# Start-up gaps, a reordered first product and an earlier split of two weight blocks in a mixing and FFN kernel

## What was changed

- The filler matmuls get chosen widths; three small ones on constants run before the first data, one is added before the bias matmul, and the two behind the bias broadcast are gone.
- The DMA that writes the bias rows to DRAM is issued by SyncE instead of ScalarE, and ScalarE places both mixing matrices one after the other.
- att_spread is computed on GpSimd instead of VectorE, and GpSimd makes B11's low part in four quarters instead of two halves.
- In the first pair the first product runs its twelve head matmuls (376 columns) first and then its twelve tails (136 + 136 columns, with the side columns), and only the tails wait for the side's low part.
- B12's low part lies in T2's high place. T1 is split directly after T3, at the start of the second pair; T2's high part is taken after the last product with B12.
- In the second pair VectorE sums the mix for pair 3 first of all; ScalarE places it before the fourth routing result.

```diff
@@ -296,6 +296,9 @@
                         sp.wait_ge(out_stored[k][s], 8 * (p - k))
                     sp.dma_start(out_sb[k][s][:, :], x_rows[p, s, :, :]).then_inc(res_in[k][s], 16)
 
+            sp.wait_ge(bias_ready, 1)
+            sp.dma_start(bias_dram.rearrange("s (b c) -> b s c", b=B),
+                         bias_rows[:, :].rearrange("b (s c) -> b s c", s=2)).then_inc(bias_out, 16)
             sp.wait_ge(bias_out, 16)
             for m in range(2):
                 load_x(1, m)
@@ -346,13 +349,25 @@
             for m in range(2):
                 nc.gpsimd.memset(mix_w[m][:, :], 0.0).then_inc(zeros_set, 1)
 
+            pool.wait_ge(pick_set, 5)
+            pool.wait_ge(att_step, 4)
+            nc.gpsimd.tensor_tensor(att_spread[:, :].rearrange("j (t k) -> j t k", k=K),
+                                    own_tile[:, :].unsqueeze(2).broadcast_to([P, NT, K]),
+                                    att_n[:, :].unsqueeze(1).broadcast_to([P, NT, K]), ALU.mult).then_inc(spread_set, 1)
+
             pool.wait_ge(a_in, 16)
             for n in range(WP):
                 nc.gpsimd.tensor_copy(w_hi[w_piece(B11, n)], w_raw[w_piece(T2, n)]).then_inc(w_hi_set[B11], 1)
-            for n in range(WP):
-                pool.wait_ge(w_hi_set[B11], n + 1)
-                nc.gpsimd.tensor_tensor(w_lo[w_piece(B11, n)], w_raw[w_piece(T2, n)],
-                                        w_hi[w_piece(B11, n)].bitcast(f32), ALU.subtract).then_inc(w_lo_set[B11], 1)
+
+            def quarter(blk, n):
+                at = blk * BLOCK + n * BANK
+                return slice(None), slice(at, at + BANK)
+
+            for n in range(HALF):
+                if n % (HALF // WP) == 0:
+                    pool.wait_ge(w_hi_set[B11], n // (HALF // WP) + 1)
+                nc.gpsimd.tensor_tensor(w_lo[quarter(B11, n)], w_raw[quarter(T2, n)],
+                                        w_hi[quarter(B11, n)].bitcast(f32), ALU.subtract).then_inc(w_lo_set[B11], 1)
 
             def add_to(blk, of, done):
 
@@ -402,7 +417,7 @@
                 add_to(T3, 1, t3_made)
 
             def second_pair():
-                pool.wait_ge(w_lo_set[B11], WP)
+                pool.wait_ge(w_lo_set[B11], HALF)
                 pool.wait_ge(neg_t3_set, WP)
                 add_to(T2, 0, t2_made)
                 pool.wait_ge(w_lo_set[B21], WP)
@@ -424,39 +439,42 @@
 
         @block.tensor
         def _(pe):
-            def keep_warm(times):
-
-                for _ in range(times):
-                    nc.tensor.matmul(pb[:, 0:BANK], hot[:, 0:P], hot[:, :], start=True, stop=True)
-
+            def keep_warm(*columns):
+
+                for n in columns:
+                    nc.tensor.matmul(pb[:, 0:n], hot[:, 0:P], hot[:, 0:n], start=True, stop=True)
+
+            zeros = nc.const_aps.tensor(0.0, (P, P))
+            for _ in range(3):
+                nc.tensor.matmul(pb[:, 0:P], zeros, zeros, start=True, stop=True)
             pe.wait_ge(hot_set, 1)
             pe.wait_ge(consts_set, 1)
-            keep_warm(2)
+            keep_warm(512, 512)
             pe.wait_ge(params_in, 16)
             nc.tensor.matmul(mlp_ps[1][:, 0:P], w0_sb, cond_t, start=True, stop=True).then_inc(mlp_mm, 1)
-            keep_warm(1)
+            keep_warm(512)
             pe.wait_ge(mlp_act, 1)
             nc.tensor.matmul(mlp_ps[0][:, 0:P], w1_sb, h1[:, :], start=True, stop=True).then_inc(mlp_mm, 1)
-            keep_warm(1)
+            keep_warm(512, 256)
             pe.wait_ge(mlp_act, 2)
             nc.tensor.matmul(mlp_ps[1][:, 0:K], h2[:, :], w2_sb, start=True, stop=True).then_inc(mlp_mm, 1)
-            keep_warm(3)
+            keep_warm(512, 512, 512, 512)
             pe.wait_ge(att_step, 4)
             pe.wait_ge(pick_set, 2)
             for m in range(2):
                 nc.tensor.matmul(att_bc[:, m * K:(m + 1) * K], pick_half[:, m * P:(m + 1) * P], att_n[:, :],
                                  start=True, stop=True).then_inc(att_bc_mm, 1)
             nc.tensor.transpose(mlp_ps[0][0:K, 0:B], att_n[:, :], ident[:, :]).then_inc(att_tr, 1)
+            keep_warm(512)
             pe.wait_ge(bk_in, 16)
             pe.wait_ge(att_t_ready, 1)
             nc.tensor.matmul(bias_ps, att_t[:, :], bk_sb[:, :], start=True, stop=True).then_inc(bias_mm, 1)
-            keep_warm(1)
+            keep_warm(512, 256)
             pe.wait_ge(bias_ready, 1)
             for b in range(2 * PAR):
                 mm = nc.tensor.matmul(bias_bc[:, b * C:(b + 1) * C], pick_row[:, b * P:(b + 1) * P], bias_rows[:, :],
                                       start=True, stop=True)
             mm.then_inc(bias_bc_mm, 1)
-            keep_warm(2)
 
             def mix_chunk(n, q, j):
 
@@ -515,18 +533,31 @@
                                           skip_group_check=True)
                 return mm
 
-            def plain_with_side(hi, lo, blk, to, j, half, begin):
+            def plain_splits(hi, lo, j, begin):
+
+                for n, (y, w) in enumerate(((hi, w_hi), (hi, w_lo), (lo, w_hi))):
+                    yield (y[:, j * P:(j + 1) * P], w, (begin and j == 0 and n == 0),
+                           (not begin and j == HALF - 1 and n == 2))
+
+            def plain_head(y, w, start, stop, blk, to, j):
+
+                at = blk * BLOCK + j * BANK
+                nc.tensor.matmul(to[:, LEAD:BANK], y, w[:, at:at + HEAD], start=start, stop=stop,
+                                 skip_group_check=True)
+
+            def plain_tail(y, w, start, stop, blk, to, j, half):
 
                 at = blk * BLOCK + j * BANK
                 side = SIDE0 + (half * HALF + j) * SD
-                for n, (y, w) in enumerate(((hi, w_hi), (hi, w_lo), (lo, w_hi))):
-                    start, stop = (begin and j == 0 and n == 0), (not begin and j == HALF - 1 and n == 2)
-                    nc.tensor.matmul(to[:, LEAD:BANK], y[:, j * P:(j + 1) * P], w[:, at:at + HEAD],
-                                     start=start, stop=stop, skip_group_check=True)
-                    tail = bass.AP(w[:, :].tensor, at + HEAD, [[WCOLS, P], [side - at - HEAD, 2], [1, SD]])
-                    mm = nc.tensor.matmul(to[:, BANK:BANK + 2 * SD].rearrange("p (a n) -> p a n", a=2),
-                                          y[:, j * P:(j + 1) * P], tail, start=start, stop=stop,
-                                          skip_group_check=True)
+                tail = bass.AP(w[:, :].tensor, at + HEAD, [[WCOLS, P], [side - at - HEAD, 2], [1, SD]])
+                return nc.tensor.matmul(to[:, BANK:BANK + 2 * SD].rearrange("p (a n) -> p a n", a=2), y, tail,
+                                        start=start, stop=stop, skip_group_check=True)
+
+            def plain_with_side(hi, lo, blk, to, j, half, begin):
+
+                for y, w, start, stop in plain_splits(hi, lo, j, begin):
+                    plain_head(y, w, start, stop, blk, to, j)
+                    mm = plain_tail(y, w, start, stop, blk, to, j, half)
                 return mm
 
             def plain_product(hi, lo, high_w, low_w, to, j, begin):
@@ -569,7 +600,7 @@
 
                 a11, a12, a22 = ((op_hi[o], op_lo[o]) for o in (A11, A12, A22))
                 a21 = (a21_hi, a21_lo)
-                b12 = (w_hi[w_block(T4)], w_hi[w_block(T1)])
+                b12 = (w_hi[w_block(T4)], w_hi[w_block(T2)])
                 b22 = (w_hi[w_block(B22)], w_lo[w_block(B22)])
 
                 def wait_low(done, j):
@@ -578,12 +609,18 @@
 
                 wait_operand(A11, p)
                 if first(p):
+                    for j in range(HALF):
+                        pe.wait_ge(w_lo_set[B11], j + 1)
+                        for y, w, start, stop in plain_splits(*a11, j, True):
+                            plain_head(y, w, start, stop, B11, pa, j)
                     pe.wait_ge(side_lo_set, 1)
+                    for j in range(HALF):
+                        for y, w, start, stop in plain_splits(*a11, j, True):
+                            plain_tail(y, w, start, stop, B11, pa, j, 0)
                 else:
                     pe.wait_ge(plain_out, 1)
-                for j in range(HALF):
-                    wait_low(w_lo_set[B11], j)
-                    plain_with_side(*a11, B11, pa, j, 0, True)
+                    for j in range(HALF):
+                        plain_with_side(*a11, B11, pa, j, 0, True)
                 pe.wait_ge(a21_hi_set, p + 1)
                 pe.wait_ge(a21_lo_set, p + 1)
                 if first(p):
@@ -781,16 +818,13 @@
             nc.scalar.copy(att_t[:, :], mlp_ps[0][0:K, 0:B]).then_inc(att_t_ready, 1)
             act.wait_ge(bias_mm, 1)
             nc.scalar.copy(bias_rows[:, :], bias_ps).then_inc(bias_ready, 1)
-            act.wait_ge(bias_ready, 1)
-            act.dma_start(bias_dram.rearrange("s (b c) -> b s c", b=B),
-                          bias_rows[:, :].rearrange("b (s c) -> b s c", s=2)).then_inc(bias_out, 16)
-            place_mix(0, 0)
+            for m in range(2):
```

(26 more changed lines are left out.)

## The program it belongs to

```python
h = gelu(cond @ W0 + b0); h = gelu(h @ W1 + b1)
att = softmax(h @ W2 + b2)                        # B x K
agg_w = einsum('bk,koi->boi', att, weight)
y = einsum('boi,bih->boh', agg_w, x) + (att @ bias_k)[:, :, None]
base = einsum('bsd,od->bso', y, base_W)           # 1024 x 1024
logits = einsum('bsd,ed->bse', y, router_W)
rw = top-2 of softmax(logits), normalised
mid = einsum('bsd,edr->bser', y, lora_A) * rw
return x + base + einsum('bser,erd->bsd', mid, lora_B) * 2
```

## The kernel as it stood

| | before |
|---|---|
| time, median of 3 | 967.26 us |
| time of the profiled execution | 968.04 us |
| its span | 966.3 us |
| PE busy | 954.1 us (99%) |
| DVE busy | 739.2 us (76%) |
| ACT busy | 236.8 us (25%) |
| POOL busy | 294.5 us (30%) |
| first matmul of the first large product | 20.80 us |
| last start-up load of a weight block (1 MB) | issued 7.34 us, landed 16.8 us later |
| x tiles of pair 1 | issued 21.83 and 22.68 us, landed 4.6 and 10.5 us later |
| bias rows to DRAM (ScalarE's queue) | issued 10.81 us, landed 9.6 us later |
| mix for pair 3 on DVE | from 82.99 us; the next piece of work begins at 87.11 us |
| low part of T1 on DVE (two halves) | from 95.85 us, 2.35 us |
| DVE idle before 63.98 us | 3.61 us |

### Profiler output for the unedited kernel

The page is one execution under the profiler, slowest core; times in us unless marked ns, Lnnn a source line. Parts: engine busy times, 40 slices in busy tenths (PEclk is TensorE's granted clock), DMA queues, the critical chain, the costliest instruction groups (busy, mean ns, idle before and its releaser), DMA issues.

```text
span 966.3 us, 17804 instructions
## 1 busy us (share of the span) xinstructions
PE 954.1 (99%) x5765; PEld 880.7 (91%) x5765; DVE 739.2 (76%) x1641; ACT 236.8 (25%) x541; POOL 294.5 (30%) x228
## 2 busy tenths in 40 slices
PE   8999899999999999999999999999999999999997
PEld 6998799999999999999999999999999999999996
DVE  5858878777778777778777778777788777787774
ACT  5435122222122222222222222222222222222210
POOL 3002331233331333321333321333322333322331
PEclk9999999999999999999999999999999999999999
DMA  8766143332343332343333343323342323432311
GB/s 341 190 199 179 51 136 115 111 117 89 114 136 111 112 106 100 114 136 110 113 101 105 114 135 107 115 95 106 119 135 98 122 89 104 131 128 96 131 47 44
DMA packets 46693, 116.04 MB, mean 120 GB/s; under 512 B 20432, under 2 KB 20560, under 8 KB 45520
## 3 DMA queue, kind: packets, MB, share of 16 engines
q1 hardware_dynamic: 45824, 111.54, 34.6%
q0 software_dynamic: 576, 4.19, 2.2%
q10 hardware_dynamic: 272, 0.03, 0.0%
HBM read 77.97 MB, written 33.59 MB: 115 GB/s over the span
## 4 chain that ended last, share of the span: by engine, by line
PE 95%; DVE 3%; issue 1%; ACT 0%; POOL 0%; DVEq 0%; POOLq 0%; ACTq 0%
PE pc L499 17%; PE pb L510 13%; PE pa L510 12%; PE y_ps L471 11%; PE pb L513 9%; PE pa L513 9%; PE pd L499 8%; PE pc L554 4%; PE pd L554 4%; PE pc L536 1%; PE pa L524 1%; PE pd L536 1%; PE pb L524 1%; PE pd L544 1%; DVE w_lo L928 1%
## 5 line engine op out<-in xcount | busy, mean ns | idle before, releaser
L471 PE MATMUL y_ps<-mix_w,x_sb 128*128 128x128 f32 x1024 | 194.9, 276 | 0.1
L394 POOL TENSOR_TENSOR out_sb<-out_sb,u 128x512 f32<-128x512 f32 x90 | 127.8, 1449 | 202.2 <-DVE u L1109 202.2
L471 PEld LDWEIGHTS y_ps<-mix_w,x_sb 128*128 128x128 f32 x1024 | 168.6, 191 | 12.8 <-DVE ya L1014 0.5
L364 POOL TENSOR_TENSOR ya<-ya 128x512 f32<-128x512 f32 x30 | 40.4, 1345 | 384.6 <-DVE ya L1014 384.6
L1014 DVE TENSOR_TENSOR ya<-y_ps,bias_sb 128x512 f32<-128x512 f32 x128 | 87.7, 685 | 39.2 <-PE y_ps L471 35.7
L499 PE MATMUL pc<-w_hi,s_hi 128*128 128x512 f32 x240 | 99.1, 413 | 0.0
L510 PE MATMUL pa<-w_hi,a_hi 128*128 128x376 f32 x240 | 94.6, 394 | 0.7 <-ACT p L825 0.7
L499 PE MATMUL pc<-w_hi,s_lo 128*128 128x512 f32 x240 | 94.4, 393 | 0.0
L499 PE MATMUL pc<-w_lo,s_hi 128*128 128x512 f32 x240 | 93.8, 391 | 0.0
L810 ACT ACTIVATE exps<-logits,neg_max 128x8 f32<-128x8 f32 x64 | 19.3, 301 | 271.3 <-DVE neg_max L1031 271.3
L817 ACT ACTIVATE mid_hi<-pd 128x128 fp32r<-128x128 f32 x62 | 17.2, 278 | 276.1 <-PE pd L544 276.1
(11 more groups left out here) (214 smaller groups left out, 2554.7 us busy)
## 6 DMA issues: line engine op xcount, KB each, us to landing
x_sb<-in_x SPq DMA_DIRECT2D x64, 512.0 KB, 3.9
out_sb<-in_x SPq DMA_DIRECT2D x64, 512.0 KB, 4.3
out<-out_sb SPq DMA_DIRECT2D x64, 512.0 KB, 2.7
w_raw<-in_base_t SPq DMA_DIRECT2D x5, 1024.0 KB, 12.3
w_raw<-neg POOLq DMA_DIRECT2D x4, 1024.0 KB, 11.4
bias_sb<-bias_rows SPq DMA_DIRECT2D x62, 64.0 KB, 4.9
w_raw<-in_side SPq DMA_DIRECT2D x1, 544.0 KB, 8.7
lb_raw<-in_lora_b SPq DMA_DIRECT2D x1, 512.0 KB, 15.0
```

What stands on the lines that cost most here:

```text
L364: nc.gpsimd.tensor_tensor(y_block(0, 1), y_block(0, 1), y_block(0, 0), ALU.subtract).then_inc(s3_set, 1)
L394: nc.gpsimd.tensor_tensor(o, o, u2[:, :], ALU.add).then_inc(done, 1)
L471: mm = nc.tensor.matmul(y_ps[q % 2][:, j * P:(j + 1) * P], x_sb[m][:, c * P:(c + 1) * P], mix_w[m][:, :], start=True, stop=True)
```

## Forecast, written ahead of the run

TensorE was taken to bound the kernel, busy nearly throughout, so only gaps and slow stretches could be won. From 967.3 us, about 2 us net up front and 4.2 us around the second pair's end gave 961.0 us, range 957.8 to 963.8.

## On the chip

Run time stayed within half a per cent, down by 0.2%.

| | before | after |
|---|---|---|
| median of 20 executions | 967.39 us | 965.57 us |
| single executions | 966.67 to 968.49 us | 961.85 to 969.24 us |
| ratio after/before | | 0.998, 95% interval 0.997 to 0.9989 |
| the profiled execution | 968.04 us | 963.33 us |
| its span | 966.3 us | 961.5 us |

The change makes the kernel 0.2% faster, clear of the uncertainty. The second number to look at is the spread: the kernel before stays within 1.8 us, the changed one covers 7.4 us. Its twenty executions fall into two groups with nothing between: nine from 961.85 to 964.09 us and eleven from 965.36 to 969.24 us. The median lies at the lower edge of the long group, and the profiled execution belongs to the short one, so its trace alone would flatter the change.

The account below looks back on a forecast made before the run.

Parts of the forecast that it names:

- The second pair: Around the second pair's end, work moved out of VectorE's backlog removes TensorE's wait for u2 and its slow clock: about 4.2 us gained.
- The start: Up front, dropped fillers, faster mixing chunks and no wait for the side columns' low part: together 2 to 3.4 us gained.
- mixing chunks brought to speed by more filler: At the start, fuller filler may speed the eight mixing chunks that take 3.43 us: up to 1.5 us gained.
- What is given back: First pair: bias rows on SyncE's queue delay x loads about 3 us; TensorE can wait 1 to 2 us.
- the forecast's case for the other side: First pair: late x tiles stall TensorE 5 us or more, its clock falls, another 1.7 us; both gains eaten: 968 us.

## Review

### Why the prediction was wrong

The time was forecast at 961.0 us (957.8 to 963.8) and measured as 965.57 us. The direction, and the step that carries most of the gain, held; the sum failed at the start of the kernel.

**The main cause.** The change without its queue move is worth about 6.5 us (4.7 us in the second pair, 1.8 us at the start), and the move of the bias rows from ScalarE's DMA queue to SyncE's gives part of it back. With that move alone undone, the changed kernel took 960.99 us (959.35 to 962.16), against 963.18 us for the changed kernel in the same series, a cost of 2.2 us, and 965.57 us in the series of 20, which is 4.6 us more. On SyncE's queue the bias rows stand behind the 1 MB weight loads and land 13.6 us after their issue instead of 9.6, SyncE issues pair 1's x tiles only then, and the second tile lands at 36.4 us instead of 33.2, beside an accumulating DMA. TensorE waited 0.9 and 1.5 us for it in two traces. With the bias rows still on SyncE's queue, but the accumulating DMA kept back until the tile has landed, the wait went and the kernel took 960.54 us.

**What the traces add.** In each of the eight traces, take the time at which pair 1's last quarter begins (the first pd matmul, at about 46 us) from the time of that execution. The rest is 917.4 us in all six kernels with the second pair's part and 922.0 us in the two without. So the second pair's part is worth 4.6 us, and everything else that tells these executions apart has happened before 46 us. There the traces stand at 45.9 and 45.7 us for the changed kernel, 44.1 with the bias rows back on ScalarE's queue, 43.9 with the accumulating DMA kept back, 49.4 with the x tiles later still, and 46.1 for the kernel before. Single traces of one and the same start differ too, by up to 0.8 us: the kernel with the second pair's part alone stands at 45.3 us, and its start is that of the kernel before.

**The second pair: right, a little small.** The forecast took the mix for pair 3 and T1's low part out of VectorE's backlog, and let TensorE's wait of 2.4 us for u2 (a partial sum of the seven-product scheme, made by VectorE) and the slow clock behind it (1.7 us) go, about 4.2 us. With this part alone in the kernel before, the time was 962.77 us, 4.7 us less, and u2 came at 103.4 instead of 107.5 us. In the changed kernel's trace it came 3.7 us earlier, and the slices behind it had a granted clock of 1.00 instead of 0.72 and 0.71.

**The start: mis-sized.** The forecast was 2 to 3.4 us, of which up to 1.5 us from mixing chunks brought to speed by more filler. That did not happen: the eight first chunks took 3.5 to 3.7 us in four traces with the new filler and 3.0 to 3.6 us in three with the old one, and in a second trace of the changed kernel the granted clock was 0.50 (1.2 GHz) from 10 to 16 us, through nearly all of them. Without the queue's effect the start brought 962.77 - 960.99 = 1.8 us; its likely sources are the dropped fillers and the reordered first product, which begins at 18.6 to 19.4 us in five traces with the changed start and at 20.0 to 20.8 us in three without. On the clock, the Trainium skill says in "TensorE: Matmul & The Clock Gate", section "Part 1: The HAM clock gate", that it is set by how busy TensorE has been recently. The traces agree where the engine idles in front of a fall (2.4 us ahead of the slices at 0.72 and 0.71 in the kernel before); they also show that the fuller filler did not keep the clock up in this start.

**What is given back: the step that failed.** The forecast saw the queue, a delay of about 3 us (measured 2.6 us at the issue), and a wait of 1 to 2 us, and called the net a gain of about 2 us up front. Its own terms, 2 to 3.4 us less 1 to 2 us, give 0 to 2.4 us with a middle of 1.2. And it treated the wait as a fixed sum. It is a near tie between a transfer and its use, moved by DMA traffic, and it differs between executions: 0.9 and 1.5 us in the two traces. Where it was longer, the clock fell as well; that fall stood only in the forecast's case for the other side. With the x tiles issued 1.6 us later than in the second trace of the changed kernel, the wait was 3.2 us, the granted clock 0.71 and 0.72 in the two slices behind it, and the kernel took 967.4 us, 4.2 us more. The effect is more than twice the delay of the issue. What the runs showed in place of the gain of 2 us up front is a small loss: against 962.77 us for the kernel with the second pair's part alone, the changed kernel took 963.18 us in the same series, 0.4 us more, and 965.57 us in the series of 20, 2.8 us more.

That the forecast of 961.0 us equals the 960.99 us of the kernel without the queue move is chance: the forecast counted a wait that this kernel does not have and a faster mixing that did not come.

**What stays open.** None of the changed kernel's executions of 965.4 to 969.2 us was traced; that they lost their time in the same wait is inferred. The kernel with later x tiles reaches that level by it, and both kernels without the wait stay under 962.2 us. The mean granted clock that was kept of each execution supports the fall of the clock: six of the eleven long executions stand at 0.992 to 0.994, and none of the nine short ones under 0.996, where the second trace of the changed kernel, slow at the start only, has 0.996, and the one with later x tiles, slow at the start and behind the wait, 0.994. The other five long ones, at 0.996 to 0.998, are not told apart by it. The series of 20 lies 2.4 us above the later one: more than half of its executions are long, against one of six there; why a given execution becomes long, and whether the share itself changed, is not known. The 1.8 us of the start were not split among the dropped fillers, the reordered product and the work moved to GpSimd.

### What to carry to other kernels

Before a small transfer is moved to another engine's queue, look at what stands ahead of it there and at what its completion releases: 32 KB behind 1 MB loads held up everything that waited for it. A gain that moves an engine earlier also moves it towards its next load, so the slack of each following transfer (landing against first use) belongs in the sum. Where a change leaves a tie, look at the spread of several executions and not at one trace; and count a possible fall of the clock with the wait that precedes it.

### What the runs showed of the hardware

- The same 32 KB write landed in 9.3 to 9.6 us on ScalarE's queue (three traces) and in 13.3 to 15.3 us on SyncE's (five traces), with the same loads in flight. "DMA: Bandwidth & Descriptors" of the Trainium skill says under "Queues, rings and completion order" that each DMA engine takes turns between the queues that have work. The traces fit that: the profile has the write in a queue of its own when ScalarE issues it (q10, 0.03 MB), and there it lands about 4 us ahead of the last of SyncE's loads, while in SyncE's queue it lands within half a microsecond behind the last 1 MB load issued ahead of it in all five traces (at 24.36 us behind one that lands at 24.2 in the changed kernel's first trace). The same page says under "Issuing engines are not separate DMA queues" that issuing from several engines only saves the sequencer's time; here the choice of queue moved a landing by 4 us and the kernel by 2.2 us, and the measurement decides.
- A 512 KB load took 11.0 to 12.2 us where an accumulating DMA of 1 MB was issued within 1.2 us of it (four traces), 7.5 to 10.5 us where that followed 1.8 to 2.9 us later (three traces), and 6.8 us where it was kept back.
- Behind a TensorE wait of 1.5 us the granted clock stayed at 1.00; behind waits of 2.4 us (the kernel before, on u2) and 3.2 us (late x tiles) it fell to 0.50 (1.2 GHz) for some 3 us, read as 0.71 and 0.72 in slices of 3 us, a cost of 1.5 to 1.7 us each time.
- In four of the eight traces, the first of the changed kernel among them, the clock's record stands at 1.00 over the first mixing chunks, but in that one they take 3.73 us, just as in the second trace of the same kernel, where the record stands at 0.50. For the first microseconds of this kernel the duration of known instructions says more than that record.
